# A fused embedding, selective-scan and feed-forward kernel: convolution moved to TensorE, half of the decay broadcast moved to DMA

## What was changed

The convolution becomes eight float32 products a unit on TensorE, with the four taps of each channel as diagonal 128x128 weights, summed in the PSUM bank FB; the bias goes into the Silu. The bf16 split of dt, its store and its load cover only the first two groups. The last two groups' dt goes to DRAM in float32 (`ds`) and comes back by DMA with every row repeated over 64 partitions, one transfer for each of the two sequences and each four steps, 8 KB a partition, two chunks of four steps ahead, issued by ScalarE's queue. The second exp reads it from SBUF; 17 steps of 32 leave their decay in SBUF and the others in PSUM. The embedding gathers of a unit are issued apart, and all tables of beats are new.

```diff
-PE_DT1 = [4, 6, 4, 4, ...]
-EVICTED = [2, 6, 8, 15, 16, 17, 20, 21, 24, 25, 29, 31]
+EVICTED = [1, 2, 3, 4, 5, 6, 7, 8, 14, 16, 17, 18, 19, 21, 22, 23, 24]
+CHUNK = 4
+D_CHUNKS = 4
+AHEAD = 2
+NEAR = PH * NB * Q
-DVE_LATE = {"carry": 0, "cv1a": 16, "cv1b": 16, "cv2a": 16, "cv2b": 16, "cv3a": 16, "cv3b": 16, "wl": 36, "dt": 39}
+DVE_LATE = {"carry": 11, "wl": 35, "dt": 40}
...
-        CONVW = sb("CONVW", [128, K2, TAPS])
+        CONVD = sb("CONVD", [128, K2, TAPS, 128])
-        DTR1 = sb("DTR1", [128, PH, Q, D], BF16)
-        SEL1 = sb("SEL1", [128, 128], BF16)
-        ER = sb("ER", [128, E_RING, PH * D])
+        DTW = sb("DTW", [128, D_CHUNKS, CHUNK, PH * D])
...
+            def write_wide(n, first=False):
+                late(sp, None, n, first).after("dve", "dt")
+                for g in range(PH):
+                    rows = slice(NEAR + NB * Q * g, NEAR + NB * Q * (g + 1))
+                    sp.dma_start(ds[n % 2, :, :, :, g].rearrange("h b q d -> (b q) h d"),
+                                 PKDT[rows]).then_inc(wide_written[n % 2], 16)
...
             def exp_second(T):
                 if T == 0:
                     return
-                act.wait_ge(dt_ready[1], T)
-                if evicted(T) and T > E_RING:
-                    act.wait_ge(v_done, T - E_RING)
-                f(decay(T), dt_bank(T)[:, :], ACT.Exp, scale=ACOL[:, 0:1]).then_inc(a_ready[1], 1)
+                for b in range(NB):
+                    act.wait_ge(wide_loaded[T // CHUNK % D_CHUNKS][b], (T // CHUNK // D_CHUNKS + 1) * 16)
+                if not evicted(T):
+                    act.wait_ge(a_ready[0], T)
+                f(decay(T), wide_dt(T), ACT.Exp, scale=ACOL[:, 0:1]).then_inc(a_ready[1], 1)
...
+            def load_wide(c, b):
+                T = CHUNK * c
+                n, t = divmod(T, TU)
+                h, q = divmod(t, Q)
+                if t == 0 and b == 0:
+                    act.wait_ge(wide_written[n % 2], wide_count(n))
+                if c >= D_CHUNKS and b == 0:
+                    act.wait_ge(v_done, T - CHUNK * (D_CHUNKS - 1) - 1)
+                x = ds[n % 2, h, b, q:q + CHUNK].rearrange("q g d -> (q g d)")
+                rows = slice(N * b, N * (b + 1))
+                act.dma_start(DTW[rows, c % D_CHUNKS].rearrange("p q d -> p (q d)"),
+                              x.unsqueeze(0).broadcast_to([N, CHUNK * PH * D])).then_inc(wide_loaded[c % D_CHUNKS][b], 16)
...
+            def conv(k, tap):
+                def step(n, first=False):
+                    ...
+                    last = mm(FB[:, k * TOK:(k + 1) * TOK], CONVD[:, k, tap, :], XM[:, k, :, tap:tap + TU],
+                              start=(tap == 0), stop=(tap == TAPS - 1))
...
-            def scan_dt(T, e):
+            def scan_dt(T):
...
-                else:
-                    row = dt_tile(h)
-                    rows = slice(row, row + 32)
-                    last = mm(dt_bank(T)[:, :], SEL1[rows, :], DTR1[rows, :, q, :], start=True, stop=True,
-                              tile_position=(row, 0))
```

More of the change, by code:

```diff
@@ L61 @@
 LATE_STEPS = {
-    "pe": ["xm", "z", "dt", "bc", "xt"],
-    "act": ["xnT", "xm", "cv0", "silu_x", "silu_z", "dtx", "na", "e", "bc", "cs", "xt", "hi_xb", "ln", "mid_xb",
+    "pe": ["xm", "z", "cv", "dt", "bc", "xt"],
+    "act": ["xnT", "xm", "silu_x", "silu_z", "dtx", "na", "e", "bc", "cs", "xt", "hi_xb", "ln", "mid_xb",
             "hi_dt", "mid_dt"],
-    "dve": ["carry"] + [f"cv{tap}{k}" for tap in (1, 2, 3) for k in "ab"] + ["wl", "dt"],
+    "dve": ["carry", "wl", "dt"],
     "pool": ["w", "r1_xb", "cl", "lo_xb", "r1_dt", "lo_dt"],
@@ L92 @@
[L92 to L98, removed]
@@ L99 @@
-DVE_LATE = {"carry": 0, "cv1a": 16, "cv1b": 16, "cv2a": 16, "cv2b": 16, "cv3a": 16, "cv3b": 16, "wl": 36, "dt": 39}
-DVE_BACK = {"gate": 2, "h1": 18, "st": 18, "ag": 21, "hn0": 23, "hn1": 23, "columns": 32, "sm": 33, "qm": 53}
-DVE_OUT = {"out": 76}
+SP_LATE = {"hi": 12, "mid": 12, "lo": 12, "wide": 14, "rows0a": 18, "hi_dt": 23, "mid_dt": 23, "lo_dt": 26,
+           "decay0": 26, "rows0b": 30, "decay1": 31}
+SP_NEXT = {"rows1": 11}
+POOL_EARLY = {"gather0": 0, "gather1": 11, "rs1": 25, "hres0": 26, "hres1": 26, "rs2": 28}
@@ new lines @@
+POOL_LATE = {"w": 12, "r1_xb0": 16, "r1_xb1": 18, "cl0": 18, "cl1": 19, "lo_xb0": 20, "lo_xb1": 21, "r1_dt": 22,
+             "lo_dt": 25}
+POOL_BACK = {"rs": 10, "permute": 14}
+POOL_FILL = {"cs1": 2, "cs2": 14, "cs3": 17, "cs0": 29}
+POOL_HALF = {"rs": 27}
+ACT_EARLY = {"embT": 41, "h0": 48}
+ACT_LATE = {"xnT0": 0, "xnT1": 0, "xm0": 10, "xm1": 10, "silu": 18, "dtx": 21, "na": 22, "e": 23, "bc": 24, "cs": 24,
+            "xt": 27, "hi_xb": 28, "ln": 33, "mid_xb": 39, "hi_dt": 42, "mid_dt": 45}
@@ L102 @@
+ACT_BACK = {"yT": 9, "store": 18, "hnT": 25, "hid0": 34, "hid1": 36, "hid2": 37, "hid3": 40, "hid4": 42, "hid5": 45,
+            "hid6": 46, "hid7": 46, "gelu": 50}
+ACT_HALF = {"yT": 43, "hnT": 62}
+DVE_EARLY = {"st1": 50, "ag1": 50, "xa0": 51, "xa1": 52, "st2": 52, "ag2": 53, "xn0": 57, "xn1": 59}
+DVE_LATE = {"carry": 11, "wl": 35, "dt": 40}
+DVE_BACK = {"gate": 1, "h1": 17, "st": 18, "ag": 19, "hn0": 23, "hn1": 26, "columns": 30, "sm": 33, "qm": 53}
+DVE_OUT = {"out": 73}
 DVE_LAST = {"out": 63}
-DVE_HALF = {"gate": 33, "h1": 52, "st": 52, "ag": 54, "hn": 62, "sm": 63}
+DVE_HALF = {"gate": 35, "h1": 51, "st": 51, "ag": 54, "hn": 56, "sm": 62}
@@ L114 @@
[L114 to L117, removed]
+PE_LATE = {"xm0a": 0, "xm0b": 0, "xm1a": 1, "xm1b": 4, "z0a": 4, "z0b": 4, "z1a": 6, "z1b": 8, "cv0a": 11,
+           "cv0b": 11, "cv0c": 11, "cv0d": 13, "cv1a": 13, "cv1b": 15, "cv1c": 15, "cv1d": 15, "dt0a": 16,
+           "dt0b": 17, "dt1a": 18, "dt1b": 18, "bt": 21, "bca": 22, "bcb": 23, "xt": 25}
@@ new lines @@
+PE_BACK = {"yT": 8, "wo0a": 11, "wo0b": 12, "wo1a": 14, "wo1b": 14, "hnT": 25, "s": 30, "hid0a": 32, "hid0b": 32,
[3 rows of a table added]
+PE_OUT = {"out1_0": 50, "out1_1": 50, "out1_2": 50, "out1_3": 50, "out1_4": 52, "out1_5": 52, "out1_6": 52,
+          "out1_7": 54, "out0_0": 54, "out0_1": 55, "out0_2": 56, "out0_3": 58, "out0_4": 61, "out0_5": 63,
+          "out0_6": 65, "out0_7": 70}
+PE_LAST = {"out1_0": 50, "out1_1": 50, "out1_2": 50, "out1_3": 51, "out1_4": 52, "out1_5": 52, "out1_6": 52,
+           "out1_7": 53, "out0_0": 54, "out0_1": 55, "out0_2": 55, "out0_3": 56, "out0_4": 58, "out0_5": 59,
+           "out0_6": 60, "out0_7": 60}
@@ L119 @@
+PE_HALF = {"yT": 36, "woa": 47, "wob": 47, "hnT": 57, "s": 58}
 LORA_SLOT = 12
 BEATS = 2 * TU
[L122 to L129, removed]
@@ L131 @@
-ACT_A1 = [0, 1, 2, 3, 5, 6, 5, 4, 3, 2, 3, 2, 2, 2, 2, 2, 2, 3, 3, 3, 4, 5, 4, 6, 5, 4, 4, 2, 1, 1, -2, 0]
-EVICTED = [2, 6, 8, 15, 16, 17, 20, 21, 24, 25, 29, 31]
+PE_DT0 = [5, 5, 5, 7, 7, 8, 8, 8, 9, 7, 9, 6, 5, 6, 5, 6, 7, 6, 7, 7, 8, 8, 6, 8, 5, 7, 7, 5, 5, 5, 5, 6]
+PE_Y = [-3, -5, -5, -3, -4, -6, -4, -4, -4, -5, -3, -4, -3, -2, 0, -1, -6, -4, -4, -2, 0, -5, -5, -3, -1, 0, -4, -2,
+        -2, 0, -3, -1]
+ACT_A0 = [1, 2, 3, 2, 2, 4, 5, 7, 6, 7, 9, 3, 2, 3, 4, 5, 6, 4, 4, 6, 4, 3, 3, 4, 3, 5, 4, 3, 4, 3, 0, 1]
@@ L152, in by_slot, with build @@
     return {t: [steps[name] for name in slots if slots[name] == t] for t in sorted(set(slots.values()))}
-def build(nc, idx, table, proj, win, wdtb, wc2, wout, w1, w2, lng, lnb, convw, convb, alog,
-          dp, bdt, b1, b2, scale, ident, sel, sel1, own, half, maskq, xs, bs, out):
+def build(nc, idx, table, proj, win, wdtb, wc2, wout, w1, w2, lng, lnb, convd, convb, alog,
+          dp, bdt, b1, b2, scale, ident, sel, own, half, maskq, xs, bs, ds, out):
     ctx = ExitStack()
@@ L277, in build @@
         decay_rows = [[sem(f"decay_rows_{par}_{h}") for h in range(T2)] for par in ("even", "odd")]
-        decay1_rows = [sem(f"decay1_rows_{h}") for h in range(T2)]
+        wide_written = [sem(f"wide_written_{par}") for par in ("even", "odd")]
+        wide_loaded = [[sem(f"wide_loaded_{i}_{b}") for b in range(NB)] for i in range(D_CHUNKS)]
         zeroed_rows = sem("zeroed_rows")
-        dt_ready = [sem(f"dt_ready_{e}") for e in range(HALVES)]
+        dt_ready = sem("dt_ready")
         lora_in_loaded = sem("lora_in_loaded")
@@ L352, in dt_bank, with wide_dt, wide_count @@
             return DT[T % len(DT)]
+        def wide_dt(T):
+            return DTW[:, T // CHUNK % D_CHUNKS, T % CHUNK]
+        def wide_count(n):
+            return (n // 2 + 1) * (PH * 16)
         def evicted(T):
@@ L358, in decay @@
         def decay(T):
[L360 removed]
+            return wide_dt(T) if evicted(T) else dt_bank(T)[:, :]
         def u_bank(T, e):
@@ L447, in load_dt0 @@
                                     x[b, :, 0:PH]).then_inc(decay_rows[par][h], 16)
[L449 to L455, removed]
         def by_token(ap):
@@ L471, in build @@
         FIRST = [(IDENT[:], ident), (PROJ[:], proj)]
-        FRONT = [(LNG[:], lng), (LNB[:], lnb), (WIN[:], win), (CONVW[:], convw), (CONVB[:], convb),
```

(159 more changed lines are left out.)

31 lines of the change are left out of this document (6 added, 25 removed), and 6 rows, old and new, of the table PE_BACK.

## The computation

```python
h = einsum('bse,de->bsd', emb_table[x], proj_w)              # x (64, 256), D = 256
x1 = layernorm(h)
xn = layernorm(x1) * ln_g + ln_b
x_main, z = split(einsum('bsd,ed->bse', xn, W_in), 2)
xc = depthwise_causal_conv(x_main, conv_w)                   # 4 taps for each channel
x_conv = silu(xc + conv_b)
dt = softplus(einsum('bsd,ed->bse', x_conv, W_dt) + b_dt)
Bm, Cm = x_conv @ W_B.T, x_conv @ W_C.T                      # STATE_DIM = 64
def step(h, inp):                                            # h: (64, 256, 64), 256 steps in sequence
    h = exp(A * dt_t[..., None]) * h + xc_t[..., None] * B_t[:, None, :]
    return h, einsum('bdn,bn->bd', h, C_t) + xc_t * Dp
y = ys * silu(z)
h = h + einsum('bsd,ed->bse', y, W_out) + x1
h = h + ffn(layernorm(h))          # 256 -> 1024 -> 256, exact gelu, rank-16 products of tokens added
```

## The kernel as it stood

| what | value |
|---|---|
| median of 3 runs | 733.42 us (732.86 to 733.62) |
| the profiled execution: its time, its span | 734.99 us, 733.2 us |
| spans of the cores in it | 726.4 to 733.2 us |
| busy: TensorE, VectorE, ScalarE, GpSimd | 625.9, 634.0, 501.4, 520.1 us |
| the chain that ended last | TensorE 54%, VectorE 18%, issue 7%, GpSimd 3%, ScalarE 2% |
| mean granted clock of TensorE, slowest core | 0.953 |
| DMA | 42.89 MB in 61,209 packets, mean 58 GB/s |

### Its profile

How to read it: one execution, slowest core, us unless ns; L and a number is a source line. 1 busy time by engine, 2 the same in 40 slices (tenths; PEclk the granted TensorE clock), 3 DMA queues, 4 the chain that set the end, 5 groups by cost and what they waited for, 6 DMA issues and landing times.

```text
span 733.2 us, 15763 instructions; the slowest of 8 cores (726.4 to 733.2 us)
## 1 busy us (share of the span) xinstructions
PE 625.9 (85%) x5106; PEld 336.3 (46%) x5106; DVE 634.0 (86%) x1331; ACT 501.4 (68%) x833; POOL 520.1 (71%) x682
## 2 busy tenths in 40 slices
PE   1626867898998998998989998998989898989998
PEld 0412422244554544554644554454545454435567
DVE  6335998999999999999999999999999997998851
ACT  1343885578685888678776878588777878657732
POOL 3264699867887689867977598758987597766620
PEclk9866997699999999999999999999999999989999
DMA  6352322420234122330434023421333023400000
GB/s 176 81 124 63 57 66 61 77 42 3 74 82 79 26 64 63 72 47 17 108 62 72 18 65 79 71 31 41 87 69 60 15 71 84 80 21 2 1 15 15
DMA packets 61209, 42.89 MB, mean 58 GB/s; under 512 B 26648, under 2 KB 55560, under 8 KB 60104
## 3 DMA queue, kind: packets, MB, share of 16 engines
q1 hardware_dynamic: 57736, 36.81, 23.8%
q10 hardware_dynamic: 2880, 4.56, 2.0%
q0 software_dynamic: 512, 0.53, 0.6%
HBM read 22.40 MB, written 19.40 MB: 57 GB/s over the span
## 4 chain that ended last, share of the span: by engine, by line
PE 54%; DVE 18%; issue 7%; POOL 3%; ACT 2%; another core or an unknown queue 0%; DVEq 0%; ACTq 0%; POOLq 0%
PE Y L1641 12%; PE DT L1616 7%; DVE HR L1296 6%; PE U L1593 5%; DVE V L1286 5%; DVE HR L1278 4%; PE BA L1555 4%; PE DT L1620 4%; PE FA L1420 2%; PE FB L1520 2%; PE BA L1520 2%; POOL V L758 2%; PE BA L1420 2%; PE FB L1420 1%; PE BA L1523 1%
## 5 line engine op out<-in xcount | busy, mean ns | idle before, releaser
L758 POOL TENSOR_TENSOR V<-AR,HR 128x256 f32<-128x256 f32 x510 | 400.4, 792 | 137.6 <-DVE HR L1278 69.6
L1278 DVE TENSOR_TENSOR HR<-V,U 128x256 f32<-128x256 f32 x512 | 211.9, 414 | 25.2 <-PE U L1593 10.3
L820 ACT ACTIVATE AR<-DT,ACOL 128x512 f32<-128x512 f32 x255 | 172.3, 684 | 40.7 <-PE DT L1616 38.6
L1296 DVE TENSOR_TENSOR HR<-V,U 128x512 f32<-128x512 f32 x256 | 173.6, 678 | 0.0
L1641 PE MATMUL Y<-HR,CS 128*32 128x256 f32 x2048 | 152.3, 399 | 0.0
L820 ACT ACTIVATE DT<-DT,ACOL 128x512 f32<-128x512 f32 x159 | 105.0, 661 | 59.8 <-PE DT L1620 58.6
L1593 PE MATMUL U<-RM,LS 32*128 32x256 bf16 x1024 | 103.3, 280 | 35.6 <-DVE HR L1278 32.8
L1616 PE MATMUL DT<-DTR,SEL 128*128 128x512 bf16 x255 | 101.0, 403 | 18.7 <-DVE V L1286 12.7
L1286 DVE TENSOR_TENSOR V<-DT,HR 128x512 f32<-128x512 f32 x159 | 108.3, 681 | 5.5 <-ACT DT L820 5.3
L1620 PE MATMUL DT<-DTR,SEL 32*128 32x512 bf16 x255 | 100.2, 397 | 8.3 <-ACT AR L820 7.1
L820 ACT ACTIVATE ER<-DT,ACOL 128x512 f32<-128x512 f32 x96 | 65.9, 687 | 40.2 <-PE DT L1620 40.2
(11 more groups left out here) (154 smaller groups left out, 827.3 us busy)
## 6 DMA issues: line engine op xcount, KB each, us to landing
RM<-rows_x SPq DMA_DIRECT2D x32, 144.0 KB
RM<-rows_x SPq DMA_DIRECT2D x60, 72.0 KB
rows_x<-HI SPq DMA_DIRECT2D x16, 192.0 KB, 2.3
rows_x<-MID SPq DMA_DIRECT2D x16, 192.0 KB, 2.3
rows_x<-LO SPq DMA_DIRECT2D x16, 192.0 KB, 2.3
LS<-rows_b SPq DMA_DIRECT2D x32, 72.0 KB
LS<-rows_b SPq DMA_DIRECT2D x60, 36.0 KB
W<-in_w ACTq DMA_DIRECT2D x2, 1024.0 KB, 7.5
```

The source lines that it names most:

```text
L758: tt(V[:, 0, cols], AR[:, T % A_RING, cols], HR[:, (t - 1) % H_RING, 0, cols], ALU.mult).then_inc(v_pool_done, 1)
L820: return nc.scalar.activation(dst, src, func, **kw)
L1278: tt(HR[:, T % H_RING, 0, cols], V[:, 0, cols], u_bank(T, 0)[:, cols], ALU.add).then_inc(h_pool_done if g == 0 else h_done, 1)
L1296: tt(HR[:, t % H_RING, 1], V[:, 1], u_bank(T, 1)[:, :], ALU.add).then_inc(h_done, 1)
```

## Expected

VectorE was taken to bound the steady part, busy 76.6 us of 80 (TensorE 73.9). From 733.4 us, 19 saved and 4 lost at the start gave 718, plus 1 for stalls: 719 us, 80% range 708 to 732.

## On the chip

The edit cost 5.0% of the run time.

The changed kernel takes 770.73 us (median), against 733.14 us beside it: a ratio of 1.0505, with a 95% interval of 1.0481 to 1.0530. The forecast was 719 us.

The account below looks back on a forecast made before the run.

Parts of the forecast that it names:

- 1 us for all stalls by DMA: Whole kernel: the allowance for stalls, 1 us, added to 718 us to give 719 us.
- 7.5 us against a lead of 20 us: New wide DMA: two half-megabyte transfers land in about 7.5 us, issued 20 us ahead.
- the strongest way to be slower: Unit's end: wide transfers delay bf16 dt stores and loads, 3.5 us a unit; slower by over 0.2%: chance 0.11.
- The 743 us: Time if bf16 dt is delayed at each unit's end: about 719 + 7 x 3.5 = 743 us.
- saving and start: Terms of the sum: 19 us off in seven units, 4 us added at the start.
- VectorE loses 2.7 us a unit: VectorE, steady part: six convolution operations off, 3.3 us; five slower products on, 0.6 us; 2.7 us less a unit.
- if VectorE's 3.4 us of idle time stays as it is: VectorE, each unit: condition for the 19 us saving, that its 3.4 us idle a unit is unchanged.
- TensorE gets no longer: TensorE, each unit: 32 broadcasts off, 12.3 us; eight float32 products on, 6.1 us; counted only as no longer.
- The start gets worse by 4 us: Before step 1: more weights, convolution on a slower clock and first wide chunks add an estimated 4 us.
- the saving of 19 us: VectorE, seven of eight units: 7 x 2.7 = 19 us off the kernel's time.

## Looking back

### Why the prediction was wrong

**The main cause.** The kernel became slower, 733.1 to 770.7 us, where 719 was forecast. The new DMA brings the second half of dt in 512 KB pieces. At the end of each unit of 32 steps but the last they run beside the small stores and loads of the first half's bf16 dt, which went from 1.6 and 2.1 us to 7.1 and 5.6 us, one behind the other. Step 31 then took 5.2 us in place of 1.9. With all wide transfers after the first four chunks cut from 512 to 16 KB, and nothing else changed, the kernel took 732.4 us in place of 770.7; with only the quarter cut that is issued in steps 25 to 30 of a unit, 740.6 us; with another quarter cut, issued in steps 9 to 14, 767.3 us. So the traffic costs 38 us, 30 of them by that collision.

The other 8 went with the rest of the wide transfers, and the traces show these late themselves. With the quarter at the unit's end cut, the two transfers that are issued in steps 1 and 2 of a unit took 14.4 us in the median and the others 5.8, and ScalarE, ready for them after 13.8 us, waited 12 to 21 us a core after the first unit. With all of them cut it did not wait there. What they stand behind was not tested: the sync queue's loads of the rows of x and B and a gather run at the same time, and in the run with 16 KB pieces these two still took 10.9 us.

**Which step failed.** The sum of the prediction had 1 us for all stalls by DMA. It asked of the new transfers only whether they land in time themselves, 7.5 us against a lead of 20 us. That the bf16 dt would be delayed at the unit's end it named as the strongest way to be slower, with 3.5 us a unit, but gave it 0.11 and left it out of the sum. This wait came, in every core: against the run without that quarter step 31 was 3.1 us longer in each of seven units (mean of the cores), and the two steps after it 0.7 us together. In them the granted clock was 0.50 for 3 to 7 us (core 5), and a matmul took 0.61 us in place of 0.39. The lead failed too: a median landing of 6.4 us agrees with the 7.5, but the lead was 6.6 to 21 us by transfer with a median of 15 (core 5), since ScalarE takes its exps up to four steps ahead, and the longest landing was 17.5 us (slowest core).

The 743 us that the prediction gave for this way was 28 short. Half of that is traffic, 38 us in place of 24.5. The other half is that, without the traffic, saving and start came to 1 us net in place of 15, as told below.

The chance should have come from the trace of the kernel before. There the stores and loads took 1.6 and 2.1 us, the last store was issued in step 24, and the last of the next unit's first loads landed 2 to 4 us before TensorE read it in step 29. That is a chain with 2 to 4 us to spare, and 2.5 times the DMA traffic was put on it (59 to 151 GB/s).

The 512-byte packets themselves hardly changed, a median of 27 ns in both traces, while packets of 8 KB in the new queue took 611 ns. So the small transfers lost their time between packets. The Trainium skill, "DMA: Bandwidth & Descriptors", section "Issuing engines are not separate DMA queues", says that transfers issued by the scalar, sync and GpSimd engines run on the same 16 DMA engines and interleave. The runs agree: with ScalarE's pieces beside them the sync queue's stores and loads took 7.1 and 5.6 us, without them 2.1 and 2.3. That the wait is for the large packets ahead is read from the traces, and no run with smaller pieces tests it.

**VectorE loses 2.7 us a unit: right, and not worth 2.7 us.** The prediction took six convolution operations off VectorE, five slower products on, and seven units times 2.7 us as 19 us off the time. With the traffic cut, VectorE worked 74.7 us a unit in place of 77.4. But six units took 476.9 us in place of 485.2 (core 5), 1.4 us less each. The step that failed is "if VectorE's 3.4 us of idle time stays as it is": it became 5.0 us. VectorE's sums waited 14.1 us for GpSimd's products in 360 us, where they had waited 3.8, and those products took 825 ns in place of 791. More of VectorE's own products now read both operands from SBUF (17 steps of 32 in place of 12). A product of GpSimd that ran at the same time as such a one, even in part, took 1004 ns in the median, any other 729 (kernel before, all cores, 230 to 590 us); with the traffic cut 127 of 291 a core did so, where it had been 96 of 287. The Trainium skill, "GPSIMD Engine Reference", section "1. Specifications", says that GpSimd shares its SBUF interfaces with VectorE, with contention from VectorE instructions with two SBUF inputs. The trace agrees; no run changed the number of such steps alone, so what it costs in time is not shown.

**TensorE gets no longer: wrong, by about 1 us a unit.** The prediction counted 12.3 us off and 6.1 on by modelled ends, and took the sum as no longer. In units 1 to 6 of core 5 TensorE's matmuls fill 74.5 us a unit before and 75.4 us with the traffic cut. By the spacing of starts, each counted up to its own length, the second dt product cost 4.4 us a unit; with it gone the U products, which had run beside it, cost 10.4 us in place of 8.5, and the eight convolution products cost 3.75. With only two of the eight products left, and the traffic cut, the kernel took 726.1 us in place of 732.4: of up to 19.7 us of TensorE's work (six products of 0.47 us in seven units) 6.3 came back. Of the saving of 19 us about 8 had not come on core 5, and these are most of them.

**The start gets worse by 4 us: it was about 7, and in another place.** The first sum came at 58 to 61 us, at most 2 us later than before in the mean of the cores, so weights and convolution cost little there. But unit 0 took 90 us in place of 84.5 (core 5), even with the later chunks cut: its first step took 9 to 11 us in place of 6.6. There ScalarE still waited 9.4 us in unit 0 for the first four chunks of the new transfers. These were whole in every run, so this was not tested by itself.

In sum, on core 5: about 7 us lost at the start and in unit 0, 8 gained in the six units after it and 2 in the last, so 4 gained, of which 1 is left in the slowest core's time; and 38 us of traffic on top.

### What to carry to other kernels

A new stream of large transfers must be checked not only against its own deadline but against every small transfer whose landing someone waits for: list those with the least slack, and keep the large pieces out of their stretch. Take its own deadline transfer by transfer, from the issue to where the reader stands ready: a median landing of 6 us hid two transfers a unit that took twice as long. Where two engines are each over 90% busy, work taken from one is worth only what the other, and their handshakes, let through; here half. Price matmuls by the spacing of their starts, not by modelled lengths, and ask what will run in the place of one that ran beside others.

### What the runs showed of the hardware

- A store of 32 KB took 7.1 us and a load of 16 KB 5.6 us beside 512 KB pieces (DMA engines 72% busy in the stretch), and 2.1 and 2.3 us with a quarter of these pieces gone at the right time; beforehand a store of 64 KB took 1.6 and the load 2.1 us.
- After an idle time of 2.5 us on TensorE a 512-column bf16 matmul took 0.61 us in place of 0.39, and four 256-column ones 0.54 us in place of 0.32. The granted clock was 0.50 for the 6.7 us after it, and 0.96 in the 80 us stretch: the wait costs more than its own length.
- A GpSimd product (128x256, float32) took 1004 ns in the median beside a VectorE product with both operands in SBUF, and 729 ns otherwise (kernel before).
- In the kernel before with the convolution alone moved to TensorE, TensorE stood 2.9 us a unit before ScalarE's Silu, and the kernel took 804 us; with pieces moved by one to three beats on both engines it took 776.
